# Row transposes ahead of the first feed-forward product: one transposing DMA per row tile in place of TensorE matmuls and PSUM copies

## The chip, the cores and the metric

The kernel runs on the 8 cores of one Trainium2 chip. Every core computes two of the 16 sequences and none talks to another, so all eight run the same program on their own data. The metric is the device time of the slowest core in microseconds.

## What is computed

One transformer layer with two residual branches, each followed by a normalization of rows:

```python
x = L0_attn_x                                     # [16, 2048, 1024], 2 sequences per core
x = _layernorm(x + attention(x, Wq, Wk, Wv, Wo))  # 16 heads of 64, rotary, causal
x = _layernorm(x + ffn(x, w1, b1, w2, b2))
# ffn: weights become mean(|w|, axis=1) * sign(w)
h = jax.nn.gelu(jnp.einsum('bsd,hd->bsh', x, bw1) + b1, approximate=False)  # 1024 -> 4096
out = jnp.einsum('bsh,dh->bsd', h, bw2) + b2                                # 4096 -> 1024
```

## The kernel before

Each core has 4096 rows, cut into 32 row tiles of 128 rows, numbered m. Eight blocks u of four tiles (512 rows) go through the feed-forward part. A planner written in Python (class Planner) decides ahead of time, with costs and due times, in which order each engine runs its work; the five engine programs then walk through one common list of events and wait on semaphores. Every engine's queue is strictly in order, SyncE's (SP) too, which issues nearly all DMAs of the second half.

The first half of the program is the attention: scores (L1014), exponentials on ScalarE (L1113), products with V (L1039, L1049), with projections filled in between. In its last stretch the planner begins the output projection of the first tiles: a unit ("W", m, hf) is 8 matmuls (L989) into one of the two banks of psF and gives half a row tile, 128 rows by 512 columns. Behind it hangs a chain for tile m: w_add adds the residual on VectorE (L1305), bn_stats and bn_aggr give mean and variance (L1309, L1317), ln_root on GpSimd (L905, L908), ln_norm on VectorE (L1324), and ln_out on GpSimd, which writes two things: the row tile in bf16 into x2bf[m % 2] (L917), and the row tile plus b2 in f32 in place (L921). SP then stores the latter to memory (x2_store, L823). The next tile but one needs that store to have landed, since ybuf has two buffers.

The first product of the feed-forward part wants the model dimension on partitions, so every bf16 row tile has to be transposed. A unit ("T", m, hf) does half a tile: four matmuls of a 128x128 block with the identity (L997) into a bank of psF, and a copy to x2f on VectorE (t_evict, L1335). The tile has two such units, the kernel 64.

After the attention the order on TensorE is a script (write_script). For each block u it holds 32 products f1 (u, fc) of 8 matmuls each (L1066), then 4 products f2 (u, j) of 64 matmuls each (L1091). Behind every second f1 stands one unit, W or T, of the next block, 13 per block (more in block 0), and a W unit behind each of the first three f2. f1 (u, 0) waits until all four tiles of its block are transposed; f1 (0, 0) waits also for the last exponential of the attention.

SP's queue in this half holds, in the planner's order: xres_load (L818, the residual's rows), x2_store (L823), xr_load (L831, reads the stored rows back for the second residual), y_store (L835), aw_load (L809, attention output for four tiles, 1 MB). xr_load of the first two rows waits for the end of the attention's products.

Of the kernel before, what the change touches and what calls it, by code (L numbers as in the profile page):

```python
# [18 lines left out]
NPAIR, NT, NDC, NFC, NBLK = 8, 16, 8, 32, 4  # L19
# [5 lines left out]
NP2 = NSEQ * NPAIR  # L25
PER = NST // NP2
NG = NP2 * NBLK
NTILE = NSEQ * NT
# [48 lines left out]
class Planner:  # L77
# [118 lines left out]
    def begin_at(self, u):  # L196

        k, ended = u[0], self.ended
        if k in "QK":
            P, b = u[1], u[2]  # L200
            i = len(self.qk)
            need = [("x_load", P // 8, b), ("wqk_load", P)]
            if P >= 2:
                need.append(("scores", last_step(P - 2, 3) - 1))
            if i >= 5:
                need.append(("rope", self.qk[i - 5]))
        elif k == "V":
            s, h, t = u[1:]
            need = [("x_load", s, t // 4), ("wv_load", s, h)]
            if s == 1:  # L210
                need.append(("pv", last_step(4 * h + 3, 3) - 1))
        elif k == "N":
            need = [("square", ("Q",) + u[1:]), ("square", ("K",) + u[1:])]
        elif k == "B":
            need = [("n_reduce", ("N",) + u[1:])]
        elif k == "A":
            need = [("w1_abs", 8 * u[1] + 7)]
        elif k == "Z":
            need = [("w2_sum", NFC - 1), ("ones_f",)]
        elif k == "W":  # L220
            need = [("aw_load", u[1] // 4), ("wo_load",), ("xres_load", u[1])]
            if u[1] < 2:
                need += [("w2_sum", NFC - 1), ("w2_sign", NFC - 1)]
            else:
                need.append(("x2_store", u[1] - 2))
        else:
            need = [("ln_out", u[1])] + ([("rope", ("K", NP2 - 1, NBLK - 1))] if u[1] >= 4 else [])
        if any(x not in ended for x in need):
            return None
        return max(ended[x] for x in need) + SLACK.get(k, 0)  # L230
# [161 lines left out]
    def finish(self, u):  # L392
# [28 lines left out]
        elif k == "V":  # L421
            s, h, t = u[1:]
            job("DVE", "v_evict", (u,), [unit, ("pv", last_step(4 * h + 3, 3) - 1) if s == 1 else None], 1)
            if t == NT - 1 and (s, h) != (1, 1):
                job("POOL", "wv_load", (s + h, 1 - h), [unit], 4, 600, 2 << 20)
            if (s, h, t) == (1, 1, NT - 1):
                for m in range(2):
                    job("SP", "xres_load", (m,), [unit], 2, 560, 512 << 10)
        elif k == "N":
            job("DVE", "n_reduce", (u,), [unit], 1)  # L430
            self.short.append(("B",) + u[1:])
        elif k == "B":
            P, b = u[1], u[2]
            job("DVE", "n_bound", (u,), [unit], 1)
            job("POOL", "n_root", (u,), [("n_bound", u), ("exp", last_step(P - 2, b)) if P >= 2 else None], 0)
        elif k == "W":
            m, hf = u[1:]
            job("DVE", "w_add", (u,), [unit, ("xres_load", m), ("x2_store", m - 2) if m >= 2 else None], 2)
            if hf == 1:
                job("DVE", "ln_mean", (m,), [("w_add", u), ("ln_norm", m - 2) if m >= 2 else None], 2)  # L440
                job("POOL", "ln_root", (m,), [("ln_mean", m)], 1)
                job("DVE", "ln_norm", (m,), [("ln_root", m)], 2)
                job("POOL", "ln_out", (m,), [("ln_norm", m), ("b2_load",),
                                             ("unit", ("T", m - 2, 1)) if m >= 2 else ("unit", ("K", 14, 3))], 2)
                job("SP", "x2_store", (m,), [("ln_out", m)], 1, 540, 512 << 10)
                job("SP", "xr_load", (m,), [("x2_store", m), ("pv", NST - 2),
                                            ("f_add", m - 2) if m >= 2 else None], 2, 540, 512 << 10)
                if m + 2 < NTILE:
                    job("SP", "xres_load", (m + 2,), [("w_add", u)], 2, 540, 512 << 10)
                if m == 3:  # L450
                    job("SP", "aw_load", (1,), [unit], 2, 560, 1 << 20)
                    job("SP", "aw_load", (2,), [("grouped", NG - 1), ("att", NG - 1)], 2, 560, 1 << 20)
                if m % 4 == 3 and 3 <= m // 4 + 2 < 8:
                    job("SP", "aw_load", (m // 4 + 2,), [unit] + self.aw_after(m // 4 + 2), 2, 560, 1 << 20)
                if self.script is None:
                    self.short += [("T", m, 0), ("T", m, 1)]
        else:
            job("DVE", EVICT[k], (u,), [unit], 1)

    def write_script(self):  # L460

        out, ahead = [], []
        for w in range(NTILE):
            ahead += [("W", w, 0), ("W", w, 1)]
            ahead += [("T", w - 1, 0), ("T", w - 1, 1)] if w % 4 else []
            ahead += [("T", w, 0), ("T", w, 1)] if w % 4 == 3 else []
        ahead = [u for u in ahead if ("unit", u) not in self.ended]
        while ("T", 3, 1) in ahead:
            out.append(ahead.pop(0))
        todo = ahead.index(("T", 7, 1)) + 1 if ("T", 7, 1) in ahead else 0  # L470
        for u in range(8):
            todo = todo if u == 0 else 13 if u < 7 else 0
            for fc in range(NFC):
                out.append(("f1", u, fc))
                if u == 0 and fc == 4:
                    out.extend([("Z", 0), ("Z", 1)])
                if fc % 2 and todo:
                    out.append(ahead.pop(0))
                    todo -= 1
            for j in range(4):  # L480
                out.append(("f2", u, j))
                if j < 3 and ahead and ahead[0][0] == "W":
                    out.append(ahead.pop(0))
        assert not ahead
        self.script, self.late, self.short = out, [], []

    def script_choice(self):
# [4 lines left out]
        if what[0] == "f1":  # L492
# [1 line left out]
            n = u * NFC + fc  # L494
            need = [("gelu", (n - 4) // NFC, (n - 4) % NFC)] if n >= 4 else [("exp", NST - 1)]
            if fc == 0:
                need.append(("t_evict", ("T", 4 * u + 3, 1)))
        elif what[0] == "f2":
            u, j = what[1:]
            n = 4 * u + j  # L500
# [58 lines left out]
def make_plan():  # L559
# [10 lines left out]
    "w1_ld0", "w1_ld1", "w1_sign", "w1_neg", "w1_acc", "a1_ev",  # L570
    "w2_ld0", "w2_ld1", "w2_sign", "w2_abs", "w2_acc", "w2_st0", "w2_st1", "a2_ev",
    "aw_ld0", "aw_ld1", "xres_ld0", "xres_ld1", "res_add", "ln_st", "ln_mv", "ln_eps", "ln_rstd",
    "ln_x", "x2_bf", "x2_b2", "x2_st0", "x2_st1", "t_ev",
    "bw2_ld0", "bw2_ld1", "bw2_ld2", "bw2_ld3", "f1", "gelu",
    "f2", "f_mul", "f_add", "f_st", "f_mv", "f_eps", "f_rstd", "f_x", "xr_ld0", "xr_ld1",
    "y_st0", "y_st1",
# [7 lines left out]
def build_program():  # L584
# [130 lines left out]
    def bank(u):  # L715
        return psF[:, bank_of[u] * 512:(bank_of[u] + 1) * 512]

    def evicted(u):
# [11 lines left out]
            return "a1_ev", u[1] + 1  # L730
        if k == "Z":
            return "a2_ev", u[1] + 1
        return "res_add" if k == "W" else "t_ev", 2 * u[1] + u[2] + 1

    stack = contextlib.ExitStack()
    SEM = {name: stack.enter_context(nc.semaphore(name)) for name in SEM_NAMES}
# [2 lines left out]
    def sync_prog(e):  # L739
# [4 lines left out]
        for ev in plan:  # L744
# [75 lines left out]
            elif what == "x2_store":  # L820
                m = ev[1]
                e.wait_ge(SEM["x2_b2"], m + 1)
                e.dma_start(out=x2_d[m], in_=ybuf[m % 2]).then_inc(SEM["x2_st%d" % (m % 2)], 16)  # L823
            elif what == "xr_load":
                n = ev[1]
                e.wait_ge(SEM["x2_st%d" % (n % 2)], 16 * (n // 2 + 1))
# [14 lines left out]
    def pool_prog(e):  # L841
# [9 lines left out]
        for ev in plan:  # L851
# [58 lines left out]
            elif what == "ln_out":  # L910
                m = ev[1]
                e.wait_ge(SEM["ln_x"], m + 1)
                if m >= 2:
                    e.wait_ge(SEM["fill_done"], units[("T", m - 2, 1)] + 1)
                else:
                    e.wait_ge(SEM["fill_done"], units[("K", 14, 3)] + 1)
                e.tensor_copy(x2bf[m % 2], ybuf[m % 2]).then_inc(SEM["x2_bf"], 1)  # L917
# [15 lines left out]
    def pe_prog(e):  # L933
        e.wait_ge(SEM["c_small"], 16 * 5)
        e.wait_ge(SEM["v_one"], 7)
        for ev in plan:
            what = ev[0]
            if what == "fill":
# [40 lines left out]
                elif kind == "W":  # L979
# [3 lines left out]
                    if i == 0:  # L983
                        if m == 0:
# [4 lines left out]
                    mm = e.matmul(ps, awb[k][:, c:c + 128],  # L989
                                  wo[:, i * 1024 + hf * 512:i * 1024 + (hf + 1) * 512],  # L990
                                  start=(i == 0), stop=last)
                else:
                    m, hf = u[1], u[2]
                    if i == 0:
                        e.wait_ge(SEM["x2_bf"], m + 1)
                    c = (hf * 4 + i) * 128
                    mm = e.matmul(ps[:, i * 128:(i + 1) * 128], x2bf[m % 2][:, c:c + 128], ident,  # L997
                                  start=True, stop=True)
                if last:
                    mm.then_inc(SEM["fill_done"], 1)  # L1000
            elif what == "scores":
# [52 lines left out]
            elif what == "f1":  # L1054
                u, fc = ev[1], ev[2]
                n = u * NFC + fc
                if fc == 0:
                    e.wait_ge(SEM["t_ev"], 8 * u + 8)
                if n == 0:
                    e.wait_ge(SEM["w1_sign"], NFC)  # L1060
                    e.wait_ge(SEM["prob"], NST)
# [90 lines left out]
    def dve_prog(e):  # L1152
        e.wait_ge(SEM["c_small"], 16 * 5)
        e.wait_ge(SEM["v_one"], 7)
        for ev in plan:
# [163 lines left out]
            elif what == "ln_norm":  # L1319
# [3 lines left out]
                e.wait_ge(SEM["ln_rstd"], m + 1)  # L1323
                e.tensor_scalar(ybuf[m % 2], ybuf[m % 2], mv[:, o:o + 1], rstd[:, o + 1:o + 2],  # L1324
                                ALU.subtract, ALU.mult).then_inc(SEM["ln_x"], 1)
            elif what == "t_evict":
                u = ev[1]
                m, hf = u[1], u[2]
                e.wait_ge(SEM["fill_done"], units[u] + 1)
                if hf == 0 and m >= 8 and m % 4 == 0:  # L1330
                    e.wait_ge(SEM["f1"], (m // 4 - 1) * NFC)
                elif u == ("T", 4, 0):
                    e.wait_ge(SEM["rope"], 2 * NG)
                c = (m % 4) * 1024 + hf * 512
                e.tensor_copy(x2f[m // 4 % 2][:, c:c + 512], bank(u)).then_inc(SEM["t_ev"], 1)  # L1335
            elif what == "f_mul":
                n = ev[1]
                e.wait_ge(SEM["f2"], n + 1)
# [109 lines left out]
```

## Time and profile before

| | us |
|---|---|
| median of 3 runs (lowest, highest) | 1974.97 (1974.31, 1975.73) |
| the profiled execution's own time | 1973.36 |
| its span, slowest core (core 0) | 1971.8 |
| spans of the other cores | 1950.5 to 1970.3 |
| TensorE busy in the span | 1818.0 |

The span goes from the first to the last instruction of one core; the execution's own time has 1.6 us around it. TensorE's busy time counts a matmul until its modelled end, so starts in the timeline tell better than busy time what a matmul costs. An idle time in square brackets names who ended it.

### The profile page before, as it was taken

To read this page: it belongs to the slowest core of one execution; us is meant where nothing else is said; L and a number is where in the kernel's file an instruction comes from. 1 tells how busy PE (TensorE), PEld (TensorE's weight loads), DVE (VectorE), ACT (ScalarE), POOL (GpSimd) and SP (SyncE) were. 2 spreads that over 40 slices of the span, in tenths; PEclk is the share of its full clock that TensorE was granted. 3 is DMA by queue.
4 is the path that set the end of the run, shared out by engine and by line. 5 is a ranking of instruction groups with operands and counts; after the bars stand their busy time and mean duration, and the time that the engine had idled before them with its cause. 6 is when DMAs were issued, how large, how long until landed. Compare 5 with 4: busy or idle time off the path is not lost.

```text
span 1971.8 us, 39224 instructions; the slowest of 8 cores (1950.5 to 1971.8 us)
## 1 busy us (share of the span) xinstructions
PE 1818.0 (92%) x12643; PEld 802.3 (41%) x12804; DVE 1024.8 (52%) x1810; ACT 925.4 (47%) x1090; POOL 414.3 (21%) x472
## 2 busy tenths in 40 slices
PE   4888988898988997888899999999999999999998
PEld 1333333343433333333344444444444444444443
DVE  2678877877778895897422314223133232331203
ACT  0478867887878895988530220311303113022130
POOL 1122112222333343433321201202112021120000
PEclk9999989999999998999999999999999999999999
DMA  8242324255442336324421212212122021210101
GB/s 142 72 106 69 95 73 103 78 118 123 112 109 64 95 108 171 103 76 152 135 97 65 86 43 97 96 51 89 54 86 98 32 107 43 86 54 33 65 1 65
DMA packets 86580, 169.97 MB, mean 86 GB/s; under 512 B 14320, under 2 KB 55664, under 8 KB 84720
## 3 DMA queue, kind: packets, MB, share of 16 engines
q1 hardware_dynamic: 79904, 144.37, 22.3%
q0 software_dynamic: 6480, 23.07, 7.6%
q8 instruction: 113, 1.85, 0.4%
q14 instruction: 83, 0.68, 0.1%
HBM read 127.54 MB, written 46.14 MB: 88 GB/s over the span
## 4 chain that ended last, share of the span: by engine, by line
PE 73%; issue 8%; ACT 6%; DVE 6%; DMA 5%; SPq 1%; POOL 0%; DVEq 0%; another core or an unknown queue 0%; ACTq 0%; POOLq 0%
PE psS L1066 23%; PE psP L1091 20%; PE psF L951 6%; PE psF L989 5%; ACT AR L1113 5%; PE psS L1014 5%; PE psP L1039 4%; PE psF L959 4%; DMA AR<-AR 3%; PE psF L1091 3%; PE psP L1049 2%; SPq L755 1%; DMA AR<-w1p 1%; DVE AR L1253 1%; DVE AR L1246 1%
## 5 line engine op out<-in xcount | busy, mean ns | idle before, releaser
L1113 ACT ACTIVATE AR<-psS,cols 128x1024 bf16<-128x1024 f32 (+3 forms) x640 | 592.7, 982 | 148.2 <-PE psS L1014 93.7
L1147 ACT ACTIVATE AR<-psS,b1s,a 128x512 bf16<-128x512 f32 x256 | 198.9, 777 | 738.5 <-PE psS L1066 738.5
L1066 PE MATMUL psS<-AR 128*128 128x512 bf16 x2048 | 460.4, 380 | 4.1 <-DVE AR L1335 4.1
L1091 PE MATMUL psP<-AR 128*128 128x512 fp8e4 x1792 | 391.3, 379 | 0.0
L1066 PEld LDWEIGHTS psS<-AR 128*128 128x128 fp8e4 x2048 | 198.4, 98 | 234.3 <-issue 7.0
L951 PE MATMUL psF<-AR 128*128 128x512 bf16 x941 | 242.9, 388 | 46.1 <-DMA AR<-wkp 18.4
L1014 PE MATMUL psS<-AR 64*128 64x512 bf16 (+3 forms) x1280 | 208.2, 357 | 59.0 <-ACT AR L1113 53.0
L1091 PEld LDWEIGHTS psP<-AR 128*128 128x128 bf16 x1792 | 174.5, 98 | 212.0 <-issue 5.1
L1343 DVE TENSOR_TENSOR AR<-psP,AR 128x1024 f32<-128x1024 f32 x28 | 34.3, 1225 | 366.5 <-PE psP L1091 366.5
L1039 PE MATMUL psP<-AR 128*32 128x512 bf16 (+3 forms) x2560 | 189.6, 360 | 1.5 <-issue 0.8
L951 PEld LDWEIGHTS psF<-AR 128*128 128x128 bf16 x1024 | 87.8, 99 | 161.6 <-issue 84.7
L1014 PEld LDWEIGHTS psS<-AR 64*128 64x128 bf16 x1280 | 65.5, 93 | 215.7 <-issue 210.8
L899 POOL TENSOR_TENSOR AR<-AR 128x512 bf16<-128x512 f32 x64 | 91.3, 1428 | 228.4 <-ACT AR L1122 222.0
L1049 PE MATMUL psP<-AR,onesb 128*32 128x512 bf16 (+3 forms) x1280 | 128.8, 357 | 8.9 <-DVE AR L1253 8.4
L926 POOL TENSOR_SCALAR AR<-AR 128x1 f32<-128x1 f32 x32 | 7.1, 221 | 612.1 <-DVE AR L1361 612.1
L959 PE MATMUL psF<-AR 128*128 128x512 bf16 x480 | 124.4, 392 | 10.9 <-DVE AR L1233 4.2
L1163 DVE CAST AR<-psF 128x512 bf16<-128x512 f32 x128 | 87.5, 688 | 60.9 <-PE psF L951 54.1
L989 PE MATMUL psF<-AR 128*128 128x512 bf16 x466 | 112.9, 382 | 5.1 <-DVE cols L1223 1.9
L1305 DVE TENSOR_TENSOR AR<-psF,AR 128x512 f32<-128x512 f32 x64 | 44.1, 688 | 139.7 <-PE psF L989 137.0
L1335 DVE CAST AR<-psF 128x512 bf16<-128x512 f32 x64 | 43.8, 689 | 113.2 <-PE psF L997 113.1
L881 POOL TENSOR_TENSOR cols<-cols 128x1 f32<-128x1 f32 x64 | 40.0, 625 | 292.3 <-DVE cols L1226 292.3
L892 POOL TENSOR_TENSOR AR<-AR 128x1024 f32<-128x1024 f32 x31 | 74.5, 2402 | 75.6 <-DVE AR L1279 75.3
(77 smaller groups left out, 1734.9 us busy)
## 6 DMA issues: line engine op xcount, KB each, us to landing
AR<-AR SPq DMA_DIRECT2D x512, 32.0 KB, 2.2
AR<-w1p SPq DMA_DIRECT2D x32, 512.0 KB, 4.2
AR<-w2p SPq DMA_DIRECT2D x32, 512.0 KB, 3.9
AR<-xs SPq DMA_DIRECT2D x32, 512.0 KB, 3.8
x_d<-AR SPq DMA_DIRECT2D x32, 512.0 KB, 2.6
AR<-x_d SPq DMA_DIRECT2D x32, 512.0 KB, 3.4
y<-AR SPq DMA_DIRECT2D x32, 512.0 KB, 2.7
AR<-xp POOLq DMA_DIRECT2D x8, 1024.0 KB, 14.7
```

The costliest lines, as they stand in the source:

```text
L899: e.tensor_tensor(aob[g % 2], numb[g % 2], denb[g % 2], ALU.mult).then_inc(SEM["att"], 1)
L951: mm = e.matmul(ps, wqk[P % 2][kind == "K"][:, i * 128:(i + 1) * 128], x_fm[b][:, i * 512:(i + 1) * 512], start=(i == 0), stop=last)
L959: mm = e.matmul(ps, x_fm[t // 4][:, c:c + 128], wv[:, i * 512:(i + 1) * 512], start=(i == 0), stop=last)
L989: mm = e.matmul(ps, awb[k][:, c:c + 128], wo[:, i * 1024 + hf * 512:i * 1024 + (hf + 1) * 512], start=(i == 0), stop=last)
L1014: mm = e.matmul(psS[:, o + c0:o + 512], k_fm[P % 2][r, k * 128:(k + 1) * 128], q_fm[P % 2][r, Ts * 512 + c0:(Ts + 1) * 512], start=True, s ...
L1039: mm = e.matmul(psN[32 * q:32 * q + 32, c0:512], vt[:, c:c + 32], pt[n % NPT][:, eh * 512 + c0:(eh + 1) * 512], start=(k == 0), stop=(k == ...
L1049: mm = e.matmul(psD[32 * q:32 * q + 32, c0:512], onesb[:, 0:32], pt[n % NPT][:, eh * 512 + c0:(eh + 1) * 512], start=(k == 0 or Ts > 0 and ...
L1066: mm = e.matmul(psS[:, (fc % 4) * 512:(fc % 4 + 1) * 512], bw1[:, dc, fc * 128:(fc + 1) * 128], src[:, :, dc, :], start=(dc == 0), stop=(d ...
L1091: mm = e.matmul(ps[:, hf * 512:(hf + 1) * 512], h_fm[c][:, j * 128:(j + 1) * 128], bw2[c // 8][:, c % 8, hf * 512:(hf + 1) * 512], start=( ...
L1113: e.activation(pt[n % NPT].rearrange("p (e q) -> p e q", q=512)[:, :, c0:512], psS[:, o:o + 1024].rearrange("p (e q) -> p e q", q=512)[:, ...
L1147: e.activation(h_fm[fc], psS[:, (fc % 4) * 512:(fc % 4 + 1) * 512], AF.Gelu, bias=b1s[:, fc:fc + 1], scale=a1[:, fc:fc + 1]).then_inc(SEM[ ...
L1163: e.tensor_copy(raw[i % 5], bank(u)).then_inc(SEM["raw_ev"], 1)
```

## The change

The T units are gone. In their place SP issues one transposing DMA per row tile (t_load): it reads x2bf[m % 2], 128 partitions by 1024 bf16 elements, and writes it transposed in eight 128x128 blocks into x2f. ln_out of tile m waits for t_load of tile m - 2 instead of for its T units; f1 (u, 0) waits for the DMAs' semaphores instead of for the copies. In the script each block has 5 units behind its first f1 pairs instead of 13. For tiles 8, 12, ... t_load waits on SP for the f1 products that still read that buffer.

```diff
@@ finish(u), k == "W", hf == 1
                 job("POOL", "ln_out", (m,), [("ln_norm", m), ("b2_load",),
-                                             ("unit", ("T", m - 2, 1)) if m >= 2 else ("unit", ("K", 14, 3))], 2)
+                                             ("t_load", m - 2) if m >= 2 else ("unit", ("K", 14, 3))], 2)
                 job("SP", "x2_store", (m,), [("ln_out", m)], 1, 540, 512 << 10)
@@
-                if self.script is None:
-                    self.short += [("T", m, 0), ("T", m, 1)]
+                job("SP", "t_load", (m,), [("ln_out", m), ("rope", ("K", NP2 - 1, NBLK - 1)) if m >= 4 else None,
+                                           ("f1", m // 4 - 2, NFC - 1) if m >= 8 else None], 1, 560, 160000)
@@ write_script
-            todo = todo if u == 0 else 13 if u < 7 else 0
+            todo = todo if u == 0 else 5 if u < 7 else 0
@@ sync_prog
+            elif what == "t_load":
+                m = ev[1]
+                e.wait_ge(SEM["x2_bf"], m + 1)
+                if m >= 8 and m % 4 == 0:
+                    e.wait_ge(SEM["f1"], (m // 4 - 1) * NFC)
+                elif m == 4:
+                    e.wait_ge(SEM["rope"], 2 * NG)
+                c = (m % 4) * 1024
+                e.dma_start_transpose(out=x2f[m // 4 % 2][:, c:c + 1024].rearrange("p (d q) -> p d q", q=128),
+                                      in_=x2bf[m % 2]).then_inc(SEM["t_ld%d" % (m % 2)], 16)
@@ pool_prog, ln_out
-                    e.wait_ge(SEM["fill_done"], units[("T", m - 2, 1)] + 1)
+                    e.wait_ge(SEM["t_ld%d" % (m % 2)], 16 * (m // 2))
@@ pe_prog, fill
-                    mm = e.matmul(ps[:, i * 128:(i + 1) * 128], x2bf[m % 2][:, c:c + 128], ident,
-                                  start=True, stop=True)
@@ pe_prog, f1
                 if fc == 0:
-                    e.wait_ge(SEM["t_ev"], 8 * u + 8)
+                    e.wait_ge(SEM["t_ld0"], 16 * (2 * u + 2))
+                    e.wait_ge(SEM["t_ld1"], 16 * (2 * u + 2))
@@ dve_prog
-                e.tensor_copy(x2f[m // 4 % 2][:, c:c + 512], bank(u)).then_inc(SEM["t_ev"], 1)
```

The events up to the first T unit of the attention's last stretch stand in the same order as before. Two places move.

TensorE in block 0 of the feed-forward part, before (L1066 is f1, L989 a W unit, L997 a T unit; x16 is two f1):

```order
2063 L1066 MATMUL psS<-AR 128x512 x16
2064 L989 MATMUL psF<-AR 128x512 x8
2065 L1066 MATMUL psS<-AR 128x512 x16
2066 L997 MATMUL psF<-ident,AR 128x128 x4
2067 L1066 MATMUL psS<-AR 128x512 x16
2068 L997 MATMUL psF<-ident,AR 128x128 x4
2069 L1066 MATMUL psS<-AR 128x512 x16
2070 L989 MATMUL psF<-AR 128x512 x8
```

The same place now (L1064 is f1, L993 a W unit):

```order
2054 L1064 MATMUL psS<-AR 128x512 x16
2055 L993 MATMUL psF<-AR 128x512 x8
2056 L1064 MATMUL psS<-AR 128x512 x16
2057 L993 MATMUL psF<-AR 128x512 x8
2058 L1064 MATMUL psS<-AR 128x512 x16
```

The T units left, and W units of following tiles moved up into their places, one behind every pair of f1.

SP at the end of the attention, before (tiles 2 and 3 of block 0; L823 is x2_store, L831 xr_load, L761 stores attention output, L809 is aw_load, L818 xres_load):

```order
425 L823 DMA x2_d<-AR 128x1024 [waits x2_b2]
426 L831 DMA AR<-x2_d 128x1024 [waits x2_st0,pv]
427 L831 DMA AR<-x2_d 128x1024 [waits x2_st1,pv]
428 L823 DMA x2_d<-AR 128x1024 [waits x2_b2]
429 L761 DMA attn_d<-AR 128x512 [waits att]
430 L809 DMA AR<-attn_d 128x8x512 [waits att_st0,att_st1,pv,att]
431 L818 DMA AR<-xs 128x1024 [waits res_add]
432 L823 DMA x2_d<-AR 128x1024 [waits x2_b2]
433 L818 DMA AR<-xs 128x1024 [waits res_add]
434 L823 DMA x2_d<-AR 128x1024 [waits x2_b2]
```

The same place now (L817 is x2_store, L826 the new t_load, L835 xr_load, L755, L803 and L812 the other three):

```order
427 L817 DMA x2_d<-AR 128x1024 [waits x2_b2]
428 L826 DMA_TRANSPOSE AR<-AR 128x8x128 [waits x2_bf]
429 L835 DMA AR<-x2_d 128x1024 [waits x2_st0,pv]
430 L817 DMA x2_d<-AR 128x1024 [waits x2_b2]
431 L826 DMA_TRANSPOSE AR<-AR 128x8x128 [waits x2_bf]
432 L835 DMA AR<-x2_d 128x1024 [waits x2_st1,pv]
433 L755 DMA attn_d<-AR 128x512 [waits att]
434 L803 DMA AR<-attn_d 128x8x512 [waits att_st0,att_st1,pv,att]
435 L812 DMA AR<-xs 128x1024 [waits res_add]
436 L817 DMA x2_d<-AR 128x1024 [waits x2_b2]
437 L826 DMA_TRANSPOSE AR<-AR 128x8x128 [waits x2_bf,rope]
438 L812 DMA AR<-xs 128x1024 [waits res_add]
```

Every t_load stands right behind the x2_store of its tile; that of tile 3 is behind one xr_load and ahead of the other.

## Rows read from the trace of the kernel before

**Rows 1.** The page's first part, and core 0 in the list of cores.

```profile
PE 1818.0 (92%) x12643; PEld 802.3 (41%) x12804; DVE 1024.8 (52%) x1810; ACT 925.4 (47%) x1090; POOL 414.3 (21%) x472
...
core 0: 1971.8 us, clock 0.981
```

**Rows 2.** Busy time by stretch: from:to, length, engines, PEclk, DMA share, GB/s.

```profile
965.40:1972.00 1006.60, 994.65 (x4732) 457.30 (x4772) 291.89 (x418) 200.14 (x257) 145.59 (x177) 1.00 0.19 68
```

**Rows 3.** The transposing matmuls' line, first from 965 us on, then up to 965.

```profile
L997 PE MATMUL psF<-ident,AR x224: 219/219/220, 992.9 to 1785.8; 128*128 128x128 bf16 x112
...
L997 PE MATMUL psF<-ident,AR x32: 219/219/230, 929.7 to 961.0; 128*128 128x128 bf16 x32
```

**Rows 4.** Timeline, TensorE: start, us, engine, line, what, count [idle before <-releaser].

```profile
989.47 3.62 PE L1066 MATMUL psS<-AR 128*128 128x512 bf16 x16
992.92 0.39 PE L997 MATMUL psF<-ident,AR 128*128 128x128 bf16 x4
993.14 3.62 PE L1066 MATMUL psS<-AR 128*128 128x512 bf16 x16
```

**Rows 5.** Timeline, TensorE, from the attention into f1 (0, 0).

```profile
960.61 0.62 PE L997 MATMUL psF<-ident,AR 128*128 128x128 bf16 x8
965.35 5.30 PE L1066 MATMUL psS<-AR 128*128 128x512 bf16 x16 [4.12 <-DVE AR L1335]
```

**Rows 6.** Timeline, VectorE, the same stretch.

```profile
957.78 0.80 DVE L1324 TENSOR_SCALAR AR<-AR,cols 128x1024 f32<-128x1024 f32 x1
...
963.70 1.29 DVE L1335 CAST AR<-psF 128x512 bf16<-128x512 f32 x2
```

**Rows 7.** Timeline, GpSimd, the same stretch: ln_out of tile 3.

```profile
958.78 1.04 POOL L917 CAST AR<-AR 128x1024 bf16<-128x1024 f32 x1 [1.54 <-DVE AR L1324]
959.96 2.35 POOL L921 TENSOR_TENSOR AR<-AR 128x1024 f32<-128x1024 f32 x1
```

**Rows 8.** Timeline, SP's queue, the same stretch.

```profile
956.41 0.32 SPq L823 DMA_DIRECT2D x_d<-AR  x1
960.78 0.80 SPq L831 DMA_DIRECT2D AR<-x_d  x2
962.39 0.32 SPq L823 DMA_DIRECT2D x_d<-AR  x1
```

**Rows 9.** The chain that ended last, 900 to 1000 us: start, us, engine, line.

```profile
941.92 0.34 PE psF L997 x4
942.36 0.70 DVE AR L1335
...
956.13 0.55 PE psF L997 x8
```

**Rows 10.** The page's DMA issues: out<-in, engine, count, KB each, us to landing.

```profile
AR<-AR SPq DMA_DIRECT2D x512, 32.0 KB, 2.2
...
x_d<-AR SPq DMA_DIRECT2D x32, 512.0 KB, 2.6
...
AR<-wqp POOLq DMA_DIRECT2D x16, 256.0 KB, 4.9
AR<-wkp POOLq DMA_DIRECT2D x16, 256.0 KB, 6.0
```

**Rows 11.** The page's DMA queues: packets, MB, share of 16 engines.

```profile
q1 hardware_dynamic: 79904, 144.37, 22.3%
```

**Rows 12.** DMA issues from 955 to 966 us, then busy time of two stretches there.

```profile
x_d<-AR SPq DMA_DIRECT2D x2, 512.0 KB, 5.9
...
961.00:965.40 4.40, 0.28 (x6) 0.14 (x3) 3.82 (x6) 1.35 (x2) 1.45 (x2) 1.00 0.82 274
965.40:967.00 1.60, 1.60 (x5) 0.50 (x6) 0.00 (x0) 0.00 (x0) 1.26 (x1) 0.50 0.65 261
```

**Rows 13.** Timeline, tile 4: its second w_add on VectorE, its x2_store on SP.

```profile
977.66 0.69 DVE L1305 TENSOR_TENSOR AR<-psF,AR 128x512 f32<-128x512 f32 x1 [3.56 <-PE psF L989]
...
986.33 0.32 SPq L823 DMA_DIRECT2D x_d<-AR  x1
```

More of the change, by code:

```diff
@@ L225, in begin_at @@
                 need.append(("x2_store", u[1] - 2))
-        else:
-            need = [("ln_out", u[1])] + ([("rope", ("K", NP2 - 1, NBLK - 1))] if u[1] >= 4 else [])
         if any(x not in ended for x in need):
@@ L460, in write_script @@
     def write_script(self):
[L462 to L468, printed above, removed]
+        out = []
+        ahead = [u for w in range(NTILE) for u in (("W", w, 0), ("W", w, 1)) if ("unit", u) not in self.ended]
+        while ahead[0][1] < 4:
             out.append(ahead.pop(0))
-        todo = ahead.index(("T", 7, 1)) + 1 if ("T", 7, 1) in ahead else 0
+        todo = sum(u[1] < 8 for u in ahead)
         for u in range(8):
-            todo = todo if u == 0 else 13 if u < 7 else 0
+            todo = todo if u == 0 else 5 if u < 7 else 0
             for fc in range(NFC):
@@ L496, in script_choice @@
             if fc == 0:
-                need.append(("t_evict", ("T", 4 * u + 3, 1)))
+                need += [("t_load", 4 * u + j) for j in range(4)]
         elif what[0] == "f2":
@@ L572 @@
     "aw_ld0", "aw_ld1", "xres_ld0", "xres_ld1", "res_add", "ln_st", "ln_mv", "ln_eps", "ln_rstd",
-    "ln_x", "x2_bf", "x2_b2", "x2_st0", "x2_st1", "t_ev",
+    "ln_x", "x2_bf", "x2_b2", "x2_st0", "x2_st1", "t_ld0", "t_ld1",
     "bw2_ld0", "bw2_ld1", "bw2_ld2", "bw2_ld3", "f1", "gelu",
@@ L732, in evicted @@
             return "a2_ev", u[1] + 1
-        return "res_add" if k == "W" else "t_ev", 2 * u[1] + u[2] + 1
+        return "res_add", 2 * u[1] + u[2] + 1
     stack = contextlib.ExitStack()
@@ L991, in pe_prog @@
                                   start=(i == 0), stop=last)
[L992 to L996, printed above, removed]
-                    mm = e.matmul(ps[:, i * 128:(i + 1) * 128], x2bf[m % 2][:, c:c + 128], ident,
-                                  start=True, stop=True)
                 if last:
@@ L1325, in dve_prog @@
                                 ALU.subtract, ALU.mult).then_inc(SEM["ln_x"], 1)
[L1326 to L1334, printed above, removed]
-                e.tensor_copy(x2f[m // 4 % 2][:, c:c + 512], bank(u)).then_inc(SEM["t_ev"], 1)
             elif what == "f_mul":
```

## The prediction

> **What bounds the kernel now.** I began with the list of cores and the busy times: core 0 is the slowest, and its TensorE is busy for 1818.0 of 1971.8 us [rows 1]. An average over the whole span doesn't say what an edit is worth, so I split it at the end of the attention. From 965.4 us on TensorE is busy for 994.65 of 1006.60 us at full granted clock; VectorE has 291.89 us of work there and the DMA engines are 19% busy [rows 2]. In that stage any matmul taken away shortens the end by its own issue time, and VectorE and DMAs have room. Then I read the seam between the halves: the last transposes of block 0 start at 960.61, and TensorE then idles 4.12 us until f1 (0, 0) at 965.35, released by VectorE's copy of the last transposes [rows 5]. So two places count: the steady stage, and this seam, where the transposed tile 3 is what TensorE waits for.
>
> **Part 1, the matmuls that leave the feed-forward stage.** 224 of the 256 transposing matmuls run after 965 us, 32 before [rows 3]. Their 219 ns are latency; the cost is the distance of starts. Four of them start at 992.92 and the next f1 at 993.14: 0.22 us per unit, 55 ns each [rows 4]. 224 x 0.055 = 12.3 us, all on TensorE and nothing behind it: -12.3 us. The page TensorE: Matmul & The Clock Gate of the Trainium skill (Part 4: PE-mode transpose) gives some 275 ns for such a block inside a kernel; by that, as an estimate, the saving would be 61.6 us, and the row above speaks against it.
>
> The copies that leave VectorE (64 x 0.69 us) free an engine that has 700 us of room in the stage: nothing.
>
> **Part 2, the seam.** Before: ln_out of tile 3 writes bf16 from 958.78 to 959.82 and the f32 part until 962.31 [rows 7]; the transposes follow on TensorE, then VectorE copies from 963.70 to 964.99, after the attention's last sums [rows 6]. Now the path is SP: xr_load at 960.78, held until the attention's products end, then x2_store of tile 3, which waits for the f32 part (962.39 before), then t_load [rows 8]. Two issues in a row start about 0.48 us apart (0.80 less one issue of 0.32). So t_load goes out between 961.8 (960.78 plus two distances, if ln_out is early, since W units of tile 3 move up) and 962.9 (962.39 plus one). I take 962.4.
>
> How long it takes is the unknown: no transposing DMA is in the trace. From below: a plain copy of 32 KB inside SBUF lands in 2.2 us [rows 10]. From above: the tile is eight 128x128 blocks of 32 KB; if each cost what that copy costs, one after another, 17.6 us. Between them: plain 256 KB loads land in 4.9 and 6.0 us [rows 10]; and the DMA queue's packets took 22.3% of 16 x 1971.8 us over 79,904, that is 88 ns each [rows 11], so 1,024 source runs of 256 bytes over 16 engines would be 64 x 0.088 = 5.6 us. I take 5.5 us in calm, nearest to these three. At the seam the DMA engines are 82% busy, and stores that land in 2.6 us elsewhere take 5.9 there [rows 10, 12]: 3.3 us more; I add half of it, since only one xr_load is ahead of t_load now. So 7.0 us: f1 (0, 0) starts at 962.4 + 7.0 = 969.4, against 965.35: +4.1 us. The granted clock is 0.50, the 1.2 GHz level, right after today's idle time [rows 12]; a longer idle time meets the same level, so I add nothing.
>
> **Part 3, the attention's last stretch.** ScalarE sets the pace there and most transposes sit in its gaps, but the chain that ended last runs through some of them: 0.34 and 0.55 us on TensorE, 0.70 on VectorE [rows 9]. I take the two on TensorE: -0.9 us; bounds 0 and -1.6.
>
> **Part 4, new waits in the steady stage.** ln_out of tile m waits for t_load of m - 2, and each t_load sits on SP right behind its tile's x2_store, ahead of the next xres_load, x2_store, xr_load and y_store. Two f1 take 3.45 us [rows 4], a W unit, of as many matmuls as one f1, half of that; so W units now stand 5.2 us apart, a tile every 10.4 us in a burst. From the second w_add of tile 4 to its store are 8.7 us, plus 2.6 to land: 11.3 [rows 10, 13]; the w_add of tile m + 2 that needs that store comes three W units later, at 15.5. Slack 4.2 us, so no new wait while a t_load holds SP for under about 10 us. The DMA that ln_out waits for has 20 us. The deadline of the block, f1 (u + 1, 0), is over 80 us after the last W unit. All hidden: 0. Cover gone, each block (8 of them) would pay its excess once.
>
> **Sum.** -12.3 + 4.1 - 0.9 + 0 = -9.1 us. The profiled execution took 1973.4 us, its span 1971.8: it would be 1964.3 and 1962.7. The median lies 1.6 us above the profiled time: 1974.97 - 9.1 = 1965.9 us. With the kindest values (t_load at 961.8, landing in 2.2, -1.6 in Part 3) it is -12.3 - 1.4 - 1.6 = -15.3: 1959.7. The case reaches up to a transpose of 9 us, where that of tile 2, issued at 956.9 (956.41 plus 0.48), still holds that of tile 3: f1 at 956.9 + 18 = 974.9, sum -3.7, 1971.3.
>
> **Rivals.** (B) *Blocks one after another, and no gain.* If transposes run strictly in turn at some 10.5 us, tile 2's lasts from 956.9 to 967.4 and tile 3's to 977.9: f1 12.5 us later. Sum -12.3 + 12.5 - 0.9 = -0.7: 1974.3. For it: tiles 2 and 3 follow within 6 us of each other; against it: 256 KB moves in 5 to 6 us otherwise. The page VectorE: DVE Perf Modes of the Trainium skill (The three transpose paths) gives 1309 ns for one 128x128 block by DMA against 390 for TensorE; eight in a row would be, as an estimate, 10.5 us, which is this rival; no row here shows such a block.
>
> (C) *Slower.* Same mechanism at the upper bound: 17.6 us each. Tile 3's lands at 956.9 + 35.2 = 992.1, +26.7 us; in block 0 the store of tile 5 is stuck behind tile 4's t_load on SP for 17.6 - 10.4 = 7.2 us, 4.2 of it slack, so TensorE waits 3.0 more. Sum -12.3 + 26.7 - 0.9 + 3.0 = +16.5: 1991.5. It decides from 10.8 us per transpose on (956.9 + 21.6 - 965.4 = 13.1). For it: a transpose spreads each 256-byte source run over 128 partitions, so it may need many more packets than 1,024, and 88 ns is paid per packet. Against it: nothing but the width of the gap to plain copies.
>
> (D) *Shorter tile distance.* The bursts of W units are denser (a tile per 10.4 us instead of 10.4 + 2 x 3.67 = 17.7), and if stores beside transposes land late, the w_add waits, then the bank, then TensorE. To undo 9.1 us it takes 1.1 us at each of 8 blocks, so a chain 5.3 us longer than today's: about 1975. The worst store seen is only 3.3 us late.
>
> That the change doesn't do what it says is excluded by the order: no T unit is left.
>
> **Chances.** Forecast 0.60, B 0.15, C 0.18, D 0.07. A measurement of this kernel can tell 0.2%, 4 us, from no change. Faster by more: 0.61 (the forecast and B's lower edge); within: 0.17 (most of B, all of D); slower: 0.22 (C and B's upper edge). The range 1960 to 1992 leaves out C's upper half and a little below.
>
> **What would show it.** In the profile of the changed kernel: f1 pairs and W units back to back, the stage from f1 (0, 0) to the end 12.3 us shorter; the landing time of the transposing DMAs, 5 to 6 us in calm, about 7 for tile 3; TensorE's idle time before f1 (0, 0) near 8 us, ended by a DMA; next to no idle time before L1064 and L993 later. The forecast is wrong if a transpose takes over 9 us or holds SP's queue for over 10, or if TensorE waits for W banks.

## The result, and the profile after

| | us |
|---|---|
| before, median of its 14 runs beside the changed kernel | 1977.62 |
| after, median of 14 runs | 1971.95 |
| ratio after / before | 0.9966, 95% interval 0.9955 to 0.9977 |
| the same pair measured once more, with the experiments | 0.9955, interval 0.9940 to 0.9969 |
| profiled execution of after, its span (core 0) | 1972.26, 1970.7 |

The changed kernel is faster by 0.34% and, in the second measurement, by 0.45%: 6.7 and 8.9 us, where 9.1 was forecast. The medians here include runs in which one half of the chip ran at a lower granted clock; the ratios, and the core means further down, leave those out.

The page of after, parts 1, 3 and the first rows of 5; rows 1 and 11 are their counterparts of before:

```profile
PE 1808.4 (92%) x12388; PEld 791.6 (40%) x12548; DVE 983.5 (50%) x1746; ACT 925.0 (47%) x1090; POOL 412.9 (21%) x472
...
DMA packets 120368, 178.31 MB, mean 90 GB/s; under 512 B 48112, under 2 KB 89456, under 8 KB 118512
...
q1 hardware_dynamic: 113696, 152.76, 25.7%
...
L1064 PE MATMUL psS<-AR 128*128 128x512 bf16 x2048 | 452.3, 381 | 7.3 <-DMA AR<-AR 7.3
L1089 PE MATMUL psP<-AR 128*128 128x512 fp8e4 x1792 | 391.3, 379 | 0.0
```

VectorE has 41 us less to do. The queue q1 has 33,792 packets more, all of them under 512 bytes (14,320 such packets before), which is 1,056 for each of the 32 transposing DMAs. The first f1 waits 7.3 us for a DMA (4.1 us for VectorE before, rows 5). f2 never waits.

The steady stage of after (stretch, length, engines, PEclk, DMA share, GB/s), against rows 2:

```profile
975.80:1970.70 994.90, 983.12 (x4508) 444.76 (x4548) 255.11 (x362) 200.20 (x257) 144.42 (x176) 0.99 0.24 76
```

It is 11.7 us shorter than that of before. Its timeline on TensorE, the counterpart of rows 4:

```profile
995.66 3.62 PE L1064 MATMUL psS<-AR 128*128 128x512 bf16 x16
999.11 1.89 PE L993 MATMUL psF<-AR 128*128 128x512 bf16 x8
1000.84 3.62 PE L1064 MATMUL psS<-AR 128*128 128x512 bf16 x16
1004.29 1.89 PE L993 MATMUL psF<-AR 128*128 128x512 bf16 x7
```

Two f1 take 3.45 us and a W unit 1.73, with nothing in between and no idle time in brackets. The distance 5.18 us between W units is the one that the prediction used.

The seam of after. TensorE first, then GpSimd, then SP, as rows 5, 7 and 8:

```profile
968.24 0.29 PE L1046 MATMUL psP<-AR,onesb 128*32 128x256 bf16 x4
975.79 6.22 PE L1064 MATMUL psS<-AR 128*128 128x512 bf16 x16 [7.27 <-DMA AR<-AR]
```

```profile
967.22 1.04 POOL L921 CAST AR<-AR 128x1024 bf16<-128x1024 f32 x1 [1.12 <-DVE AR L1322]
968.41 2.34 POOL L925 TENSOR_TENSOR AR<-AR 128x1024 f32<-128x1024 f32 x1
```

```profile
965.69 1.44 SPq L826 DMA_TRANSPOSE AR<-AR  x1
968.63 0.32 SPq L835 DMA_DIRECT2D AR<-x_d  x1
970.82 0.32 SPq L817 DMA_DIRECT2D x_d<-AR  x1
971.23 1.53 SPq L826 DMA_TRANSPOSE AR<-AR  x1
972.92 1.16 SPq L835 DMA_DIRECT2D AR<-x_d  x1
```

The bf16 rows of tile 3 are written at 968.26. Their transposing DMA goes out at 971.23, because the x2_store ahead of it on SP waits until 970.75 for GpSimd's f32 part. It lands 4.2 us later, at 975.4, and f1 starts at 975.79.

The transposing DMAs by line (duration on SP ns min/median/max, then landing us min/median/max):

```profile
L826 SPq DMA_TRANSPOSE AR<-AR x32: 1307/1470/1697, 938.5 to 1765.6; - x32
DMA to landing us min/median/max: 3.6/3.7/5.6
```

They hold SP for 1.47 us each, where a plain store holds it for 0.32, and land 3.7 us after their start.

**Reading the span apart.** The two profiled spans differ by only 1.1 us, and that is not the change's effect: the first part of the program has the same instructions in both, and its length varies from run to run. So I split each profile at starts that both kernels have, and average over the eight cores: the first W unit, the last start of the attention's last product line (L1049, L1046 in after), the first start of f1, the end. "Start to first W" is common code; the other three make the sum that the change can touch.

| kernel | start to first W | first W to last product | last product to f1 | f1 to end | sum of three | against before |
|---|---|---|---|---|---|---|
| before | 900.4 | 50.9 | 4.95 | 1006.5 | 1062.3 | |
| after | 906.1 | 50.7 | 7.80 | 994.6 | 1053.1 | -9.2 |
| after again (e4) | 903.3 | 50.9 | 7.71 | 994.5 | 1053.1 | -9.2 |

The common part differs by 5.7 us between the two first profiles for no reason in the code (2.9 for the second one of after). It blurs every timed ratio of this kernel. The last two stages repeat within some tenths. "First W to last product" scatters more: from 48.1 to 55.5 us among the cores of after, and by 1.4 us in the mean between before and e8 (below), which have the same instructions there. So a difference of under a microsecond in the sum says nothing.

### The profile page after: what moved, and what is told of

It reads as the page before. It is cut to its first block, busy times and chain, and to the rows that moved or that the text cites. A ratio compares the mean times of both kernels' runs of the same rounds, so it can differ in the third digit from the quotient of the medians.

```text
span 1970.7 us, 38529 instructions; the slowest of 8 cores (1951.5 to 1970.7 us)
## 1 busy us (share of the span) xinstructions
PE 1808.4 (92%) x12388; PEld 791.6 (40%) x12548; DVE 983.5 (50%) x1746; ACT 925.0 (47%) x1090; POOL 412.9 (21%) x472
## 4 chain that ended last, share of the span: by engine, by line
PE 75%; issue 7%; ACT 5%; DVE 5%; DMA 4%; SPq 1%; POOL 1%; DVEq 0%; ACTq 0%; another core or an unknown queue 0%; POOLq 0%
PE psS L1064 23%; PE psP L1089 20%; PE psF L955 7%; PE psS L1011 5%; PE psF L993 5%; ACT AR L1111 5%; PE psP L1036 4%; PE psF L963 4%; DMA AR<-AR 3%; PE psF L1089 3%; PE psP L1046 2%; SPq L749 1%; DVE AR L1244 1%; DVE AR L1251 1%; DMA AR<-wkp 1%
## 5 line engine op out<-in xcount | busy, mean ns | idle before, releaser
L1064 PE MATMUL psS<-AR 128*128 128x512 bf16 x2048 | 452.3, 381 | 7.3 <-DMA AR<-AR 7.3
L1064 PEld LDWEIGHTS psS<-AR 128*128 128x128 fp8e4 x2048 | 200.8, 98 | 251.3 <-issue 11.6
L1011 PE MATMUL psS<-AR 64*128 64x512 bf16 (+3 forms) x1280 | 207.6, 356 | 57.1 <-ACT AR L1111 51.3
L1046 PE MATMUL psP<-AR,onesb 128*32 128x512 bf16 (+3 forms) x1280 | 130.3, 360 | 8.1 <-DVE AR L1251 7.9
L993 PE MATMUL psF<-AR 128*128 128x512 bf16 x467 | 116.1, 384 | 7.7 <-DVE cols L1221 4.9
L1161 DVE CAST AR<-psF 128x512 bf16<-128x512 f32 x128 | 87.5, 688 | 61.4 <-PE psF L955 54.5
L1036 PEld LDWEIGHTS psP<-AR 128*32 128x32 bf16 x2560 | 60.1, 96 | 68.5 <-issue 47.8
```

The lines of the kernel that those rows point to most:

```text
L993: mm = e.matmul(ps, awb[k][:, c:c + 128], wo[:, i * 1024 + hf * 512:i * 1024 + (hf + 1) * 512], start=(i == 0), stop=last)
L1011: mm = e.matmul(psS[:, o + c0:o + 512], k_fm[P % 2][r, k * 128:(k + 1) * 128], q_fm[P % 2][r, Ts * 512 + c0:(Ts + 1) * 512], start=True, s ...
L1036: mm = e.matmul(psN[32 * q:32 * q + 32, c0:512], vt[:, c:c + 32], pt[n % NPT][:, eh * 512 + c0:(eh + 1) * 512], start=(k == 0), stop=(k == ...
L1046: mm = e.matmul(psD[32 * q:32 * q + 32, c0:512], onesb[:, 0:32], pt[n % NPT][:, eh * 512 + c0:(eh + 1) * 512], start=(k == 0 or Ts > 0 and ...
L1064: mm = e.matmul(psS[:, (fc % 4) * 512:(fc % 4 + 1) * 512], bw1[:, dc, fc * 128:(fc + 1) * 128], src[:, :, dc, :], start=(dc == 0), stop=(d ...
L1161: e.tensor_copy(raw[i % 5], bank(u)).then_inc(SEM["raw_ev"], 1)
```

## The experiments

The same table for all other kernels, each from its own profile. The last column is from the timed runs: the mean of the eight cores' spans, averaged over the runs, less the same for before. It is uncertain by about 2 us, and it checks the sums by another way; after again (e4) has -9.6 there.

| kernel | start to first W | first W to last product | last product to f1 | f1 to end | sum | against before | timed ratio (interval) | mean core, timed |
|---|---|---|---|---|---|---|---|---|
| e1 tiles 0-3 by matmul | 900.6 | 51.3 | 4.95 | 994.1 | 1050.3 | -12.0 | 0.9950 (0.9934 to 0.9966) | -11.8 |
| e2 only tiles 0-3 by DMA | 903.2 | 50.4 | 7.55 | 1007.3 | 1065.3 | +3.0 | 1.0017 (1.0004 to 1.0030) | +2.3 |
| e3 DMA ahead of the store | 903.1 | 50.7 | 6.27 | 994.2 | 1051.2 | -11.1 | 0.9940 (0.9928 to 0.9952) | -11.6 |
| e5 tile 3 alone by matmul | 906.4 | 50.8 | 5.18 | 994.3 | 1050.3 | -12.0 | 0.9946 (0.9926 to 0.9966) | -11.6 |
| e6 plain copy | 904.1 | 51.3 | 7.30 | 994.7 | 1053.3 | -9.0 | 0.9954 (0.9938 to 0.9970) | -10.1 |
| e7 eight small transposes | 902.4 | 51.4 | 21.93 | 994.4 | 1067.8 | +5.5 | 1.0026 (1.0012 to 1.0040) | +3.6 |
| e8 matmuls twice | 902.1 | 52.2 | 4.93 | 1019.0 | 1076.1 | +13.9 | 1.0043 (1.0001 to 1.0085) | +11.4 |
| e9 e5 and the copies first | 901.4 | 50.2 | 3.40 | 992.7 | 1046.3 | -16.0 | 0.9940 (0.9922 to 0.9957) | -12.8 |

**e1, e2, e4: the two halves of the change.** Which tiles go by matmul is decided per tile; the planner, the waits and the script follow.

```diff
+def by_mm(m):
+    return m < 4          # e1; in e2: m >= 4
@@
-        ahead = [u for u in ahead if ("unit", u) not in self.ended]
+        ahead = [u for u in ahead if ("unit", u) not in self.ended and (u[0] == "W" or by_mm(u[1]))]
```

> The first four row tiles are transposed by matmuls and VectorE copies as before, tiles 4 to 31 by transposing DMAs as after. Theory (the gain is the 224 matmuls' issue time in the steady stage, and the seam gives part of it back because the first f1 waits for tile 3's DMA): the seam is as before, f1 (0, 0) starts about 5.0 us after the attention's last group of products instead of 7.8, the first sixteen f1 matmuls take 5.3 us and not 6.2, the stage from there to the end is 12.3 us shorter than before; in all 12 us under before and some 3.5 under after (ratio to before 0.994). Rival (the seam costs nothing by itself, the missing gain lies in transposing DMAs that disturb the steady stage): same time as after, 7 us under before.

> The other half alone: the first four row tiles by transposing DMAs, tiles 4 to 31 by matmuls and copies as before. Theory: the seam's price alone, 2.8 us more between the attention's last products and f1 (0, 0), 0.9 us more for the first sixteen f1 matmuls at the lower granted clock, so 3 to 4 us over before (ratio 1.002), the stage after that as before. Rival (the seam costs nothing): within 1 us of before.

> The changed kernel itself, beside the three others on the same chip: 7 to 9 us under before (ratio 0.9955 to 0.9965). It serves as the common measure for the halves: if the two halves add up, it equals e1 plus e2 minus before.

In e1 TensorE waits at the seam as it did before, and the wait is VectorE's again; the rows are f1's line and its idle time by releaser (us, times), first of e1, then of e2:

```profile
L1095 PE MATMUL psS<-AR x2048: 376/379/634, 968.6 to 1897.3; 128*128 128x512 bf16 x187
...
  DVE AR L1364: 4.1, 1
```

```profile
L1095 PE MATMUL psS<-AR x2048: 379/379/631, 969.5 to 1911.5; 128*128 128x512 bf16 x187
...
  DMA AR<-AR: 8.3, 1
```

e1 keeps the whole gain of the steady stage, 1006.5 - 994.1 = 12.4 us, and pays nothing at the seam. e2 has no gain and pays 3.0 us: 2.6 more before f1, 0.9 more after it, -0.5 in the stretch ahead. The halves add up: -12.0 + 3.0 = -9.0, against -9.2 measured whole. The rival, transposes that disturb the steady stage, falls: e1 has 28 of the 32 there. The timed ratios agree in sign and order, but e1 against after (0.9950 against 0.9955, measured side by side) can't be told apart by them, nor by the mean cores (-11.8 against -9.6); that e1 is 2.8 us better rests on the stages of the profiles.

**e3: where the DMA stands on SP.**

```diff
-                job("SP", "x2_store", (m,), [("ln_out", m)], 1, 540, 512 << 10)
-                job("SP", "t_load", (m,), ..., 1, 560, 160000)
+                job("SP", "t_load", (m,), ..., 0, 560, 160000)
+                job("SP", "x2_store", (m,), [("ln_out", m)], 1, 540, 512 << 10)
```

> As after, but each transposing DMA stands ahead of its tile's x2_store on SP, so it waits only for ln_out's bf16 write. Theory (at the seam the DMA is issued late because the store ahead of it waits for the f32 part): tile 3's DMA goes out about 2.1 us earlier, right behind the read of the stored rows that is held until the attention's products end; f1 (0, 0) starts about 5.7 us after the last products instead of 7.8: 2 us under after. Rival (the DMA's landing is held by the traffic at the seam, whenever it is issued): it lands at the same time, no change against after.

SP's queue at the seam of e3, its first f1, and the line of its transposes:

```profile
961.99 0.32 SPq L835 DMA_DIRECT2D AR<-x_d  x1
962.40 1.25 SPq L826 DMA_TRANSPOSE AR<-AR  x1
964.17 0.32 SPq L817 DMA_DIRECT2D x_d<-AR  x1
```

```profile
967.69 5.11 PE L1064 MATMUL psS<-AR 128*128 128x512 bf16 x16 [5.80 <-DMA AR<-AR]
```

```profile
L826 SPq DMA_TRANSPOSE AR<-AR x32: 1232/1232/1981, 929.8 to 1753.4; - x32
...
DMA to landing us min/median/max: 3.0/3.0/5.1
```

The DMA no longer waits for the store, only for xr_load in front of it, and the seam is 6.27 us instead of 7.80, 1.5 of the 2.1 expected. On all eight cores tile 3's DMA starts 0.8 us behind the last product instead of 3.0, so the issue is early by what was expected. But f1 follows it after 5.5 us in the mean of the cores, where it is 4.8 in after: the rival, a landing that the traffic at the seam holds back, has that part. Away from the seam each transpose is quicker ahead of its store than behind it, 3.0 us instead of 3.7 to land and 1.23 instead of 1.47 on SP. That the 512 KB of the store are the reason is likely, but wasn't measured by itself.

**e5: tile 3 alone.**

```diff
+def by_mm(m):
+    return m == 3
```

> As after, but tile 3 alone, the last of block 0, is transposed by matmuls and VectorE copies. Theory (only the tile that the first f1 waits for pays at the seam; the DMAs of tiles 0 to 2 are hidden): the same as e1, 4.95 us from the attention's last group of products to f1 (0, 0), 994.1 us from there to the end, ratio to before 0.994. Rival (each of the first four DMAs costs, by the traffic or by SP's time): between e1 and after, 6 to 7 us at the seam.

The seam is 5.18 us against 4.95 and the stage behind it 994.3 against 994.1, the sum -12.0 as in e1. The DMAs of tiles 0 to 2 cost some 0.4 us; nearly the whole price was that of the one tile that the first f1 waits for.

**e6: a plain copy in its place** (the rows aren't transposed there, so the output isn't the layer's).

```diff
-                e.dma_start_transpose(out=x2f[m // 4 % 2][:, c:c + 1024].rearrange("p (d q) -> p d q", q=128),
-                                      in_=x2bf[m % 2])
+                e.dma_start(out=x2f[m // 4 % 2][:, c:c + 1024], in_=x2bf[m % 2])
```

> As after, but the DMA is a plain copy of the same 256 KB from x2bf to x2f, so the rows are not transposed and the output is not the layer's. It prices the transposition itself. Theory (the transposing DMA costs some 1.1 us more to issue and 1 to 1.5 us more to land than a plain one, and only tile 3's is seen): issue 0.33 us, landing near 2.4 us, seam 6.5 us instead of 7.8, steady stage the same as after within 0.5 us. Rival (the transposes disturb the steady stage): the stage from f1 (0, 0) to the end shorter than after's 994.5 by more than 1 us.

The copy's line:

```profile
L826 SPq DMA_DIRECT2D AR<-AR x32: 470/471/523, 934.6 to 1761.7; - x32
...
DMA to landing us min/median/max: 2.8/2.9/4.8
```

The transposition costs 1.0 us more on SP and 0.8 us more to land than a plain copy of the same 256 KB in the same place. My expectation for the seam, 6.5 us, missed: 7.30, only 0.5 under after. Of these, 3.0 are the wait for the issue, as in after, and 4.3 go from there to f1 in the mean of the cores, though the copy lands in 2.9 elsewhere. The steady stage is unchanged (994.7 against 994.6), so the transposes disturb it no more than plain copies do.

**e7: eight transposes of one block each.**

```diff
-                e.dma_start_transpose(out=x2f[...][:, c:c + 1024].rearrange("p (d q) -> p d q", q=128), in_=x2bf[m % 2])
+                for d in range(8):
+                    e.dma_start_transpose(out=x2f[m // 4 % 2][:, c + 128 * d:c + 128 * d + 128],
+                                          in_=x2bf[m % 2][:, 128 * d:128 * d + 128])
```

> As after, but each row tile goes as eight transposing DMAs of one 128x128 block. Theory (the time of a transposing DMA is mostly a fixed part, and all but tile 3's is hidden while SP is held for less than about 10 us per tile): a block lands in 2 to 2.5 us alone, eight of them hold SP for 4 to 6 us and land 6 to 8 us after the first is issued; seam 3 to 4 us longer than after, steady stage as after. Rival (blocks go one after another at 1.3 us or more each, as rival B of the prediction had it, or hold SP for over 10 us): 10 us or more per tile, seam over 6 us longer, and W units or f1 waiting in the steady stage.

SP's queue around the seam of e7 and later, then its first f1, then the line's durations:

```profile
958.99 0.38 SPq L817 DMA_DIRECT2D x_d<-AR  x1
959.46 10.73 SPq L827 DMA_TRANSPOSE AR<-AR  x8
970.67 0.32 SPq L836 DMA_DIRECT2D AR<-x_d  x1
971.09 0.37 SPq L817 DMA_DIRECT2D x_d<-AR  x1
971.55 10.61 SPq L827 DMA_TRANSPOSE AR<-AR  x8
...
1005.73 9.88 SPq L827 DMA_TRANSPOSE AR<-AR  x8
...
1279.54 13.18 SPq L827 DMA_TRANSPOSE AR<-AR  x8
```

```profile
983.63 5.94 PE L1065 MATMUL psS<-AR 128*128 128x512 bf16 x16 [21.58 <-DMA AR<-AR]
```

```profile
L827 SPq DMA_TRANSPOSE AR<-AR x256: 1078/1202/3232, 932.1 to 1784.1; - x128
...
DMA to landing us min/median/max: 2.3/2.4/9.3
```

In a row of eight, one small block holds SP for 1.2 us, nearly as long as the whole tile in one DMA (1.47). Eight hold it for 10.6 and 10.7 us at the seam and for 9.8 to 13.2 behind it, not the 4 to 6 that I had expected; the rival was right on that price. Tile 2's eight delay tile 3's store and DMAs, and the seam is 14.1 us longer than after's and 17.0 longer than before's. This is the chain of rival B of the prediction (it had 12.5 over before, at 10.5 us per tile), and it makes the kernel slower than before. But the other half of the rival fell: with SP held for over 10 us by 21 of the 28 tiles of blocks 1 to 7 (core 7), the stage behind f1 is as short as ever, 994.4, and TensorE has no idle time in it.

**e8: the transposing matmuls of tiles 4 to 31 twice, in the kernel before.**

```diff
-                    mm = e.matmul(ps[:, i * 128:(i + 1) * 128], x2bf[m % 2][:, c:c + 128], ident, ...)
+                    for _ in range(2 if m >= 4 else 1):
+                        mm = e.matmul(ps[:, i * 128:(i + 1) * 128], x2bf[m % 2][:, c:c + 128], ident, ...)
```

> The kernel before with the transposing matmuls of tiles 4 to 31 issued twice each (224 more matmuls, same results). Theory (such a matmul costs 55 ns of TensorE's time in the steady stage and nothing else): the stage from f1 (0, 0) to the end is 12.3 us longer than before's 1006.5, 1018.8. Rival (part of the gain came from the copies or banks that also left): less than 10 us longer, or more than 15.

f1 to the end: 1019.0 us, 12.5 over before, for 224 matmuls more: 56 ns each. 224 fewer (e1) gave 12.4 us. Price and gain are the same number, so neither the 56 copies' worth of VectorE time nor the banks had any part in it. The stretch ahead of the seam, where e8 changes nothing, came out 1.4 us longer, which shows the size of its scatter. The timed ratio has a wide interval that holds 1.0063, what the steady stage alone would give; the timed mean core says +11.4.

**e9: the copies ahead of the sums.**

```diff
@@ on top of e5, in pv()
+            old += [("t_evict", ("T", 3, 1))] if g == NG - 1 else []
             self.job("DVE", "num", (g,), [("grouped", g)] + old, 0)
             self.job("DVE", "dsum", (g,), [("grouped", g)] + old, 0)
```

> e5 (tile 3 by matmuls, all others by DMA) with one more edit: the last group's sums on VectorE (num, dsum), which only f2 needs, stand behind tile 3's two copies instead of ahead of them. Theory (at the seam the first f1 then waits for nothing but tile 3's bf16 rows, four instructions of 0.7 us come off the path): about 3.0 us from the last group of products to f1 (0, 0) instead of 5.2, the rest as e5, so 14 us under before (ratio 0.993) and 5 under after. Rival (another wait is just behind, GpSimd's write of the bf16 rows or the lower clock): less than 1 us better than e5.

VectorE at the seam of e9, then TensorE:

```profile
965.05 1.29 DVE L1365 CAST AR<-psF 128x512 bf16<-128x512 f32 x2 [1.93 <-PE psF L1021]
966.25 0.68 DVE L1269 TENSOR_SCALAR AR<-psP 128x512 f32<-128x512 f32 x1
```

```profile
964.54 0.63 PE L1021 MATMUL psF<-ident,AR 128*128 128x128 bf16 x8
967.66 3.61 PE L1096 MATMUL psS<-AR 128*128 128x512 bf16 x16 [2.49 <-DMA AR<-AR]
```

The copies now come right behind the transposes, and the group's sums behind them. Last product to f1: 3.40 us against 5.18, and what ends the wait is tile 2's transposing DMA, issued at 961.77 behind that tile's store and landed 5.4 us later. I had expected 3.0: this other wait stood just behind. Beyond the seam the first sixteen f1 matmuls take 3.61 us instead of 5.30 (rows 5) on this core: after the shorter idle time the granted clock is 1.00 (the stretch below), where it was 0.50 in rows 12. Six of the eight cores show this. On the other two the sixteen took 5.30 and 4.89 us after idle times of 2.73 and 2.58, so a short idle time doesn't secure the upper level. In the mean the stage behind f1 is 1.6 us shorter than in e5.

```profile
967.60:971.30 3.70, 3.61 (x16) 1.68 (x18) 1.38 (x2) 1.55 (x2) 0.00 (x0) 1.00 0.95 317
```

Core 3 of the same execution:

```profile
945.00 5.30 PE L1096 MATMUL psS<-AR 128*128 128x512 bf16 x16 [2.73 <-DMA AR<-AR]
```

In the profiles' stages e9 is 16.0 us better than before and 6.9 better than after. The timed ratio, 0.9940, says 11.9 us with 8.5 to 15.4 in its interval, and the timed mean core 12.8: both put the gain below 16.0. e1, e3 and e5 stand at 11.6 to 11.8 by the mean core, so that e9 beats them is shown by the stages of the profiles alone. e3's order on SP together with e9's, which would send tile 2's DMA earlier, wasn't tried.

## Why the prediction came out as it did

**Part 1, the 12.3 us of the steady stage: right.** e1 gives 12.4 fewer, e8 12.5 more. The price was the distance of starts, not the 219 ns in the record.

**Part 2, the seam, forecast +4.1: mechanism right, both terms mis-sized.** "Last product to f1" grew by 2.85 us. The issue of tile 3's DMA was put 2.0 us behind the last product's start (962.4 against 960.39 in before); it came 3.0 behind (971.23 against 968.24), on every core, and outside the bounds of 1.4 to 2.5 that the prediction gave it. I had counted on W units that move up to make ln_out early; ln_out came late instead, its bf16 write began at 967.22, 1.0 us before the last product's start, where in before it was 1.6 us ahead of it (rows 5, 7). Why it came late no run shows. From the issue to f1 I put 7.0 us; it was 4.6 on core 0 and 4.8 in the mean of the cores. In calm I took 5.5, and it is 3.7. One of the three figures behind that 5.5 was a price of 88 ns per packet. There are 1,056 packets, close to the 1,024 assumed, but q1's share grew by only 3.4% of 16 x 1970.7 us for 33,792 of them, as an estimate 32 ns each (25 in e3, where the share grew by 2.7%). An average over packets of all sizes, most of them over 512 bytes, is no price for 256-byte ones.

**"A longer idle time meets the same level, so I add nothing": this step failed.** The level is the same, 0.50, but it lasted longer. Two stretches of before, behind an idle time of 4.1 us, then the same two of after, behind 7.3 us:

```profile
965.30:968.60 3.30, 3.25 (x8) 1.19 (x9) 0.00 (x0) 0.00 (x0) 1.26 (x1) 0.51 0.53 185
968.60:972.60 4.00, 3.95 (x18) 1.80 (x18) 0.00 (x0) 2.73 (x3) 0.00 (x0) 0.97 0.76 259
```

```profile
975.70:979.00 3.30, 3.21 (x8) 1.17 (x9) 0.00 (x0) 0.00 (x0) 0.00 (x0) 0.50 0.97 325
979.00:983.00 4.00, 3.95 (x14) 1.58 (x14) 0.00 (x0) 2.84 (x3) 0.00 (x0) 0.74 0.33 115
```

The first sixteen f1 matmuls took 6.22 us on core 0 instead of 5.30, and 5.97 in the mean of the cores instead of 5.29; f1 to the end is 0.5 us longer in after than in e1 (0.9 longer in e2 than in before). The price doesn't grow with the idle time, though: behind 21.8 us (e7) the sixteen took 5.2 to 6.2 us, 5.71 in the mean.

**Part 3, -0.9 us in the attention's last stretch: not shown, and not excluded.** First W to last product went from 50.9 to 50.7 and 50.9, but this stage scatters. Over the three kernels that transpose tiles 0 to 3 by matmul (before, e1, e8) its mean is 51.4, over the six that do it by DMA (after, e2, e3, e4, e6, e7) 50.9: 0.5 us less, uncertain by 0.9. Zero and the forecast both lie inside.

**Part 4, nothing in the steady stage: right,** but its limit was too low. SP was held for 1.47 us per tile. The prediction allowed "under about 10 us"; in e7 most tiles behind the seam held it for longer, one of them for 13.2 us, and the stage paid nothing. Where the limit lies wasn't tried.

**The sum.** -12.4 + 2.9 + 0.5 - 0.2 = -9.2 in the profiles' stages, -9.1 forecast. That the two agree to a tenth is partly luck: the seam was put 1.2 us too high, the clock and Part 3 together 1.2 too low. The timed difference was 6.7 us (4.5 to 8.9 by its interval), in the second measurement 8.9, and 9.6 there in the mean core. Why the first stayed below the sum isn't shown; the code that both kernels share differed by more than that between two profiles.

**The rivals.** B and C needed 10 us and more per tile; one DMA per tile lands in 3.7, and it needs 1,056 packets, not the many more that C had. Cut into eight DMAs a tile does cost some 10 us of SP, 9.9 and 10.7 in the rows of e7, but in one DMA the blocks share most of that. The Trainium skill's page VectorE: DVE Perf Modes (The three transpose paths) gives 1309 ns for a 128x128 block by DMA, which makes 10.5 us for eight, as an estimate. With eight separate DMAs e7 comes near it (1.2 us of SP for each); one DMA of eight blocks stays far below, 3.7 us to land. D (W units too dense) didn't happen: no idle time in the steady stage.

## What to carry to other kernels

Where TensorE never waits, a transposing DMA per tile takes its matmuls off the path at full issue price, 55 ns per 128x128 block here, provided the result is wanted later. Where the consumer waits for the tile, keep the matmul path, or put the DMA ahead of stores that wait for something later: nearly the whole loss here hung on one tile of 32 (e5). And issue one large transpose rather than eight small ones, since each held the issuing queue for 1.1 us or more, at 32 KB as at 256 KB.

## What was not expected of the hardware

- A transposing DMA holds SP's queue for 1.2 us for 32 KB (one of eight in a row) and 1.2 to 1.5 us for 256 KB; a plain copy of 256 KB holds it for 0.47 us.
- The same transpose takes 0.7 us longer to land and 0.24 us longer on SP when it is issued right behind a 512 KB store than ahead of it (medians of after and e3). Not so at the seam: from issue to f1 are 4.8 us behind the store, and 5.5 when it goes ahead of the store and 2.2 us earlier.
- An idle time of TensorE cost more than its length here. The first sixteen f1 matmuls took 3.6 us on six of the eight cores of e9, after 2.4 to 2.8 us idle (5.3 and 4.9 on the other two). After 4.1 us (before, e1, e8) they took 5.2 to 5.3 on 23 of 24 cores. After 5 to 9 us they took 4.9 to 6.6, and after 21 to 22 us 5.2 to 6.2: behind the first few microseconds the length no longer told.
